# Moving ScalarE's steps, the diagonals and two of thirteen E halves between engines in a two-layer graph network

**Profiler page.** The page is one execution under the profiler, slowest core; times in us unless marked ns, Lnnn a source line. Parts: engine busy times, 40 slices in busy tenths (PEclk is TensorE's granted clock), DMA queues, the critical chain, the costliest instruction groups (busy, mean ns, idle before and its releaser), DMA issues.

```text
span 710.9 us, 13491 instructions
## 1 busy us (share of the span) xinstructions
PE 630.8 (89%) x5335; PEld 523.4 (74%) x5335; DVE 442.2 (62%) x921; ACT 364.9 (51%) x877; POOL 237.1 (33%) x326
## 2 busy tenths in 40 slices
PE   5879999997979797979797989798999979999994
PEld 4456778876868686868686867676777868888884
DVE  3688757986868686868686868685756333132221
ACT  2467757575858585858585848484846200000000
POOL 3326233432323232324241417421212344342422
PEclk9899999999999999999999999999999989999998
DMA  8808363754444453545454443400001055555631
GB/s 207 155 1 188 104 95 47 162 142 61 124 63 126 62 132 58 124 66 128 67 116 77 106 88 45 52 2 1 1 1 47 1 203 184 169 172 167 181 105 30
DMA packets 38550, 68.63 MB, mean 97 GB/s; under 512 B 3159, under 2 KB 30809, under 8 KB 37079
## 3 DMA queue, kind: packets, MB, share of 16 engines
q0 software_dynamic: 28544, 22.15, 21.4%
q1 hardware_dynamic: 7906, 41.68, 18.0%
q10 hardware_dynamic: 2037, 3.94, 2.2%
HBM read 67.74 MB, written 22.15 MB: 126 GB/s over the span
## 4 chain that ended last, share of the span: by engine, by line
PE 52%; ACT 20%; DVE 17%; issue 8%; DMA 1%; SPq 0%; POOL 0%; DVEq 0%; ACTq 0%; POOLq 0%
DVE Z L934 8%; ACT Z L473 8%; ACT Z L482 8%; PE accA L739 7%; PE accA L738 7%; PE accA L667 6%; PE accA L666 6%; PE accE L687 4%; PE accE L689 4%; PE accE L688 4%; PE accE L738 3%; PE accE L739 3%; DVE adjT L926 2%; ACT ub L495 2%; PE tp L594 2%
## 5 line engine op out<-in xcount | busy, mean ns | idle before, releaser
L687 PE MATMUL accE<-HI,Z 128*128 128x257 f16 x676 | 185.1, 274 | 50.9 <-DVE E L940 48.9
L934 DVE TENSOR_TENSOR Z<-adjT,Z 128x512 f32<-128x512 bf16 x169 | 130.3, 771 | 103.5 <-ACT Z L482 102.2
L689 PE MATMUL accE<-HI,E 128*128 128x257 f16 x676 | 184.0, 272 | 0.0
L688 PE MATMUL accE<-LO,Z 128*128 128x256 f16 x676 | 183.9, 272 | 0.0
L667 PE MATMUL accA<-LO,adjT 128*128 128x258 f16 x676 | 153.6, 272 | 0.0
L666 PE MATMUL accA<-HI,adjT 128*128 128x258 f16 x676 | 153.5, 272 | 0.0
L482 ACT ACTIVATE Z<-Z,sr 128x256 f32<-128x256 f32 x338 | 150.5, 499 | 0.2
L473 ACT ACTIVATE Z<-LO,sr 128x256 f32<-128x256 f32 x338 | 150.6, 499 | 0.0
L940 DVE TENSOR_TENSOR E<-Z 128x512 bf16<-128x512 f32 x169 | 125.6, 743 | 5.8
L687 PEld LDWEIGHTS accE<-HI,Z 128*128 128x128 bf16 x676 | 65.7, 97 | 79.6 <-DVE E L940 68.0
L738 PE MATMUL accA<-HI,adjT 128*128 128x257 f16 x468 | 103.5, 273 | 0.0
(11 more groups left out here) (116 smaller groups left out, 790.0 us busy)
## 6 DMA issues: line engine op xcount, KB each, us to landing
adjT_store<-adjT SPq DMA_DIRECT2D x11, 1664.0 KB, 6.7
adjT<-adjT_store SPq DMA_DIRECT2D x11, 896.0 KB, 4.7
stage<-in_adj_dram POOLq DMA_DIRECT2D x48, 192.0 KB, 5.1
adjT<-adjT_store SPq DMA_DIRECT2D x11, 768.0 KB, 6.3
stage<-in_adj_dram POOLq DMA_DIRECT2D x36, 224.0 KB, 7.9
out_dram<-late ACTq DMA_DIRECT2D x12, 256.0 KB
stage<-in_adj_dram POOLq DMA_DIRECT2D x12, 223.5 KB, 9.4
xs<-in_x_dram SPq DMA_DIRECT2D x5, 256.0 KB, 5.3
```

Of the source, the lines that this page charges most:

```text
L687: pe.matmul(dst[:, 0:D + 1], zhi, HI[:, t, 0:D + 1], start=(t == 0), stop=False)
L688: pe.matmul(dst[:, 0:D], zhi, LO[:, t, 0:D], start=False, stop=False)
L689: ins = pe.matmul(dst[:, 0:D + 1], zlo, HI[:, t, 0:D + 1], start=False, stop=(t == TILES - 1))
L934: dve.tensor_tensor(Z[:, n % RING], rows, Z[:, n % RING], ALU.mult).then_inc(mask_ok, 1)
```

**Starting point.**

| what | value |
|---|---|
| time, median of 3 runs (lowest, highest) | 709.06 us (709.0, 711.53) |
| the profiled execution: its time, its span | 712.7 us, 710.9 us |
| TensorE matmul busy | 630.8 us (89%) |
| VectorE busy | 442.2 us (62%) |
| ScalarE busy | 364.9 us (51%) |
| GpSimd busy | 237.1 us (33%) |
| mean granted TensorE clock | 0.988 of full speed |

**Task.**

```
deg = max((adj != 0).sum(-1), 1)
h = relu(layernorm(x))
# layer 0: attention over the neighbours, and a gated sum
g = h @ W_sa
s = (g @ a_left)[:, None] + (g @ a_right)[None, :]
e = where(adj != 0, exp(-leaky_relu(s, 0.01)), 0)
x_a = (e / (e.sum(1) + 1e-5)) @ g
x_b = adj @ (h @ W_g) + b_g
gate_k = sigmoid([adj @ h, h] @ W_k.T + b_k)          # k = a, b
x = x + sigmoid(gate_a * x_a + gate_b * x_b)
# layer 1: mean over the neighbours with a self term
h = relu(layernorm(x))
x = x + relu((((adj + I) @ h) / deg + h) @ W1 + b1)
```

**Modification.** Four things are done. ScalarE's steps for earlier stages move to other units: `norm1` into the next stage, `turned1` from unit 5 to 9, `half_tanh` from 6 to 7, `gate_exp` from 8 to 9, `gated_b` from 10 to 12, and `first_halves1` by one stage, to unit 6. TensorE's `turn1` goes to the end of the stage before and `dense1` from unit 7 to 11, and VectorE's steps shift to match. GpSimd makes `E2` of units 3 and 9 of stages 1 to 12 in place of VectorE. In the prologue GpSimd makes the diagonals and the two scaled score columns of every step in place of VectorE, VectorE computes the weight scales ahead of the mean subtraction, and the order of TensorE's first steps and fillers follows that; ScalarE copies the left scores after its leaky step instead of before it. At the end the order of the first pooled products changes a little.

```diff
     LAG = 6
+    GPS_UNITS = (3, 9)
...
         e2_ok = sem("e2_ok")
+        e2g_ok = sem("e2g_ok")
         unit_done = sem("unit_done")
...
+        def made_by_gps(m, u):
+            return 0 if m == 0 else (m - 1) * len(GPS_UNITS) + sum(1 for g in GPS_UNITS if g <= u)
+        def made_by_vector(m, u):
+            return m * PAIRS + u + 1 - made_by_gps(m, u)
         block = ctx.enter_context(nc.Block())
...
+            def score_parts(i):
+                pool.wait_ge(srw_ok, i + 1)
+                tiles = slice(2 * i, 2 * i + 2)
+                if i >= 1:
+                    pool.wait_ge(wide, i)
+                for e in range(2):
+                    ins = pool.tensor_scalar(diag[:, e], ident[:], srw[:, 2 * i + e, 3:4], None, ALU.mult)
+                ins.then_inc(diag_ok, 1)
+                pool.tensor_scalar(sr99[:, tiles], srw[:, tiles, 0], 1.0 - SLOPE, None, ALU.mult).then_inc(sr99_ok, 1)
+                pool.tensor_scalar(sr01[:, tiles], srw[:, tiles, 0], -SLOPE, None, ALU.mult).then_inc(sr99_ok, 1)
             def gate_columns(i):
...
             for s in range(PAIRS):
+                score_parts(s)
                 if s in (0, 1, 4):
...
+            def split_gps(m, u):
+                n = m * PAIRS + u
+                pool.wait_ge(mask_ok, n + 1)
+                hi = Z[:, n % RING].bitcast(BF16).rearrange("p v (i w) -> p v i w", w=2)[:, :, :, 1]
+                pool.tensor_tensor(E2[:, n % RING], Z[:, n % RING], hi, ALU.subtract).then_inc(e2g_ok, 1)
             def one_column(m):
...
             for m in range(1, PAIRS):
+                split_gps(m, GPS_UNITS[0])
                 residual(m - 1)
...
                     load_adj(m + 3, 0)
+                split_gps(m, GPS_UNITS[1])
                 inv_std1(m - 1)
...
                     first_halves(s)
-                    left(s)
                 if 0 <= s - 3 < PAIRS:
                     leaky(0, s - 3)
+                if s < PAIRS:
+                    left(s)
                 if s == 5:
...
                 for u in range(PAIRS + 1):
-                    if u == 6:
+                    if u == 1 and m >= 2:
+                        norm1(m - 2)
+                    if u == 6 and m >= 3:
+                        first_halves1(m - 3)
+                    if u == 7:
                         half_tanh(m - 1)
-                    if u == 8:
+                    if u == 9:
                         gate_exp(m)
-                    if u == 10:
+                        if m >= 2:
+                            turned1(m - 2)
+                    if u == 12:
                         gated_b(m)
-                    if u == 5 and m >= 2:
-                        turned1(m - 2)
-                    if u == 11 and m >= 2:
-                        first_halves1(m - 2)
                     if u < PAIRS:
...
                         expo(m, u - 1)
-                norm1(m - 1)
+            norm1(LAST - 1)
+            first_halves1(LAST - 2)
+            half_tanh(LAST)
             turned1(LAST - 1)
-            half_tanh(LAST)
             first_halves1(LAST - 1)
...
                 n = m * PAIRS + u
-                pe.wait_ge(e2_ok, n + 1)
+                if m >= 1 and u in GPS_UNITS:
+                    pe.wait_ge(e2g_ok, made_by_gps(m, u))
+                else:
+                    pe.wait_ge(e2_ok, made_by_vector(m, u))
                 if n == 0:
...
             keep_busy(16)
+            turn_weights()
+            keep_busy(10)
+            spread_weights(0, 3, 1)
+            keep_busy(10)
             turn(0)
-            turn_weights()
-            keep_busy(12)
+            keep_busy(6)
             turn(1)
-            keep_busy(8)
-            spread_weights(0, 3, 1)
-            keep_busy(8)
             project(0)
-            keep_busy(8)
             for s in range(PAIRS):
                 dense(s)
+                if s < 2:
+                    keep_busy(4)
                 widen(s)
...
                         neighbours(m + 1, u - LAG)
-                    if m >= 2 and u == 1:
-                        turn1(m - 2)
-                    if m >= 2 and u == 7:
+                    if m >= 2 and u == 11:
                         dense1(m - 2)
...
                     neighbours(m + 1, u)
+                turn1(m - 1)
...
                     pooled(0, u - 4)
-                if u == 1:
-                    turn1(LAST - 2)
-                if u == 7:
+                if u == 11:
                     dense1(LAST - 2)
+            pooled(0, 9)
             turn1(LAST - 1)
-            pooled(0, 9)
-            pooled(0, 10)
-            for u in range(3):
+            for u in range(4):
                 pooled(1, u)
             dense1(LAST - 1)
-            for u in range(3, 11):
+            for u in range(4, 10):
                 pooled(1, u)
+            pooled(0, LAST - 2)
+            pooled(1, LAST - 2)
             turn1(LAST)
...
                                   bass.AP(bias6[:].tensor, 0, [[6, P], [0, 2], [1, 6]]), ALU.add).then_inc(srw_ok, 1)
-                dve.tensor_scalar(sr99[:, 2 * i:2 * i + 2], taken[:, :, 0], 1.0 - SLOPE, None,
-                                  ALU.mult).then_inc(sr99_ok, 1)
-                dve.tensor_scalar(sr01[:, 2 * i:2 * i + 2], taken[:, :, 0], -SLOPE, None,
-                                  ALU.mult).then_inc(sr99_ok, 1)
-                dve.wait_ge(srw_ok, i + 1)
-                if i >= 1:
-                    dve.wait_ge(wide, i)
-                for e in range(2):
-                    ins = dve.tensor_scalar(diag[:, e], ident[:], srw[:, 2 * i + e, 3:4], None, ALU.mult)
-                ins.then_inc(diag_ok, 1)
...
-            row_stats(0)
-            row_stats(1)
-            minus_mean(0)
-            minus_mean(1)
             gate_weights()
...
             largest(0, 3, 1)
+            row_stats(0)
+            scales(0, 3, 1)
+            minus_mean(0)
+            row_stats(1)
             score_weights()
-            scales(0, 3, 1)
-            turned_second(0)
+            minus_mean(1)
             second_weights(0)
             second_weights(1)
+            turned_second(0)
             row_stats(2)
...
                             turn_adj(2, 1)
-                    if u == 6 and m >= 2:
-                        turned_second1(m - 2)
-                    if u == 7:
+                    if u == 6:
                         gate_args(m)
-                        if m + 2 < PAIRS:
-                            turn_adj(m + 2, 0)
+                    if u == 7 and m >= 3:
+                        second_halves1(m - 3)
+                    if u == 8 and m + 2 < PAIRS:
+                        turn_adj(m + 2, 0)
                     if u == 9:
                         gates(m)
+                    if u == 10:
                         row_stats1(m - 1)
-                    if u == 11:
+                        if m >= 2:
+                            turned_second1(m - 2)
+                    if u == 12:
                         minus_mean1(m - 1)
-                    if u == 12 and m >= 2:
-                        second_halves1(m - 2)
                     mask(m, u)
-                    split(m, u)
+                    if u not in GPS_UNITS:
+                        split(m, u)
                 if m + 2 < PAIRS:
                     turn_adj(m + 2, 1)
+            row_sums(LAST)
+            second_halves1(LAST - 2)
             turned_second1(LAST - 1)
-            row_sums(LAST)
+            row_stats1(LAST)
             second_halves1(LAST - 1)
-            row_stats1(LAST)
             minus_mean1(LAST)
```

**Effect.** Change in run time: -7.9%.

| what | before | after |
|---|---|---|
| time, median of 4 runs (lowest, highest) | 709.08 us (709.0, 711.53) | 653.13 us (650.9, 657.51) |
| ratio to before, 95% interval | | 0.921 (0.916 to 0.927) |
| span of the profiled execution | 710.9 us | 649.1 us |
| first product of stage 1's units starts at | 128.6 us | 129.9 us |
| stages 1 to 12, to the start of the last such product | 421.6 us | 358.7 us |

The lower half of the table is read from the start times of the E products (`accE<-HI,E`) in the two traces. All of the gain, 62.9 us of the profiled executions, lies in stages 1 to 12; in these two traces the stretch ahead of stage 1 became 1.3 us longer, and the end is what it was. The profiled execution of before took 712.7 us where its median is 709.1, and that of after 650.9 us where its median is 653.1, so the medians show 56 us and the spans 62.

A forecast was written before the change was run, and what follows sets the result against it. The prediction took TensorE as the fullest engine in the attention stages, waiting 48.4 us for VectorE's E halves. Its sum was 709.1 - 42 (stages) - 3 (prologue) = 664 us, between 655 and 682 us.

The forecast's parts named there:

- late by order and not by volume: Attention stages: VectorE, busy 25.1 of 32 us, is no bottleneck by volume; its E halves come late because of order.
- stood still for the turned tile and the gates: Attention stages: ScalarE waits 77.4 us for the turned tile, 33.6 for gates' arguments, 23.7 for the gate scale.
- the size of the stages' gain: Attention stages: 40 to 46 of TensorE's 48.4 us of waits for E halves go; 42 us in the sum.
- The prologue, forecast to give 3 us: Prologue: taking diagonals and score columns from VectorE, and earlier scales, gives 3 to 4 us; 3 us in the sum.
- GpSimd's two E halves: Attention stages: they relieve VectorE of about 1.5 us a stage, not on the path once the order is right.
- wait up to 4.2 us a stage: Unit 9's E half behind GpSimd's DMA issues: if met whole in 12 stages, 50 us added, 714 us; slower 0.04.
- The relief: Attention stages: GpSimd's two E halves take about 1.5 us a stage from VectorE.

**Why the gain was larger than predicted.**

**The main cause, and it was foreseen in kind.** The prediction said that the stages were late by order and not by volume, and that ScalarE stood still for the turned tile and the gates. That holds. The cause is one of these steps: ScalarE's `turned1` stood at its unit 5 and waited for TensorE's `turn1` behind unit 1, so that ScalarE could be only four units ahead where the buffers allow eight. The chain of waits of the kernel before shows it, with start, length and what:

```profile
306.92 0.45 PE tp L594 x4
307.42 0.47 issue
307.88 0.90 ACT Z L473 x2
308.78 0.80 ACT Z L482 x2
309.58 0.52 ACT wx L502
310.10 0.80 ACT Z L473 x2
310.89 0.81 ACT Z L482 x2
...
327.23 0.70 DVE E L940
327.98 0.28 PE accE L687
...
342.92 0.45 PE tp L594 x4
```

TensorE turns the tile, ScalarE goes on only then, and 20 us of ScalarE and VectorE work are chained behind it, while TensorE, which needs 12 products of 0.11 us for a unit, stops ahead of six or seven of a stage's 13 units. The next turning comes 342.92 - 306.92 = 36.0 us later. With this path alone moved the kernel took 650.3 us against 709.6, and the stages gained 57.8 us of the 62.9; with all of the change except this path it took 722.7 us. The path was moved as a whole: `turned1` and `turn1`, with `dense1`, `first_halves1` and `norm1`. The waits for the gates were the smaller part of what was foreseen: with the turned tile's path alone moved they were as long as before, 57.9 us, and a stage still took 30.5 us, so all the rest of the change was worth at most the other 5.1 us of the stages. In the kernel after, ScalarE's copy of the turned tile comes every 30.33 us:

```profile
253.66 0.57 ACT L545 ACTIVATE hTh<-tp 128x512 f16<-128x512 f32 x1
...
283.99 0.57 ACT L545 ACTIVATE hTh<-tp 128x512 f16<-128x512 f32 x1
```

**The step that failed: the size of the stages' gain, 42 us forecast, 62.9 us measured.** The prediction expected 40 to 46 us to go of the 48.4 us that the profile gives as TensorE's waits for E, and took no other loss into its sum. Both halves of that were wrong. First, nothing was left over: after the change TensorE has 0.9 us of such waits. Second, the listed waits aren't all of the loss. These are rows of the kernel before around one wait, with start, length, what, and the idle time before it:

```profile
309.72 0.27 PE L689 MATMUL accE<-HI,E 128*128 128x257 f16 x1
311.40 0.28 PE L687 MATMUL accE<-HI,Z 128*128 128x257 f16 x1 [1.41 <-DVE E L940]
311.52 0.27 PE L688 MATMUL accE<-LO,Z 128*128 128x256 f16 x1
```

A product is shown with 0.27 us, but in a stream the next one starts 0.11 us after it. At the wait the starts are 1.68 us apart, so 1.57 us are lost, and 1.41 are listed: the other 0.16 us are the last product running out, and they count as busy. A stop shorter than that isn't listed at all. Summed over the start times (a stop is two starts over 0.3 us apart) there were 77 stops in stages 1 to 12 that lost 63.3 us, of which the profile lists some 51 as idle; after the change 2 stops lost 1.2 us. The difference, 62.1 us, is nearly all of the stages' gain of 62.9 us. So of the 21 us that the term was too small, some 6 are listed waits that it left standing (48.4 - 42) and some 12 are losses that the profile counts as busy (63.3 - 51). The Trainium skill, page "TensorE: Matmul & The Clock Gate", section "Single matmul latency", has a formula that gives an estimate of (398 + 257) / 2.4 = 273 ns for an isolated product of 257 columns; that page's step "NX overlap" has back-to-back products spaced by their columns alone, by estimate 257 / 2.4 = 107 ns here. The traces show 272 to 274 ns and 110 ns, which agrees. Only the 110 ns are a check: the profile models the ends of products, while the start times, from which the lost time is summed, are read.

A better size could have been had without the waits. A stage has 13 units of 12 + 8 products, 4 transposes and 12 products of `dense1`: 260 and 12 products of 0.11 us and 0.45 us make 30.4 us. The chain above gives 36.0 us for a stage, so 5.6 us a stage was to be had, 67 us in twelve, and less in the first and the last stage (31.5 and 29.2 us before, 29.8 and 25.1 after).

**The prologue, forecast to give 3 us, cost time.** The prediction argued that VectorE was busy for 19.0 of 20 us there, and that taking the diagonals and score columns from it, with the weight scales earlier, would give 3 us. VectorE was relieved, to 15.0 us, but TensorE waits there for a small product's diagonal, the one that spreads the scores, and that diagonal now takes longer and starts later. Of GpSimd's and VectorE's diagonals, kernel after and before, the shortest, median and longest in ns:

```profile
L347 POOL TENSOR_SCALAR diag<-ident,srw x26: 592/607/1041, 24.4 to 104.0; 128x128 f32<-128x128 f32 x26
```

```profile
L902 DVE TENSOR_SCALAR diag<-ident,srw x26: 264/278/389, 23.5 to 102.2; 128x128 f32<-128x128 f32 x26
```

TensorE waited 7.2 us for these diagonals, where it had waited 3.6 us for VectorE's before. With only the diagonals and score columns back on VectorE the kernel took 645.7 us instead of 653.1, and its runs lay within 645.4 to 646.3 us where those of the change spread over 650.9 to 657.5. A lower clock may have a part in it, but the traces do not settle that. With GpSimd's diagonals the mean granted clock of the first 60 us was 0.91, 0.83 and 0.86 in three traces whose prologues are the same, and stage 1 began at 129.9, 133.6 and 137.9 us, so the lowest mean does not go with the latest start; in the last of these the clock was 0.95 from 60 to 130 us too. With VectorE's diagonals and the old order it was 0.94 in four traces, of which three began stage 1 at 124.2 to 124.5 us and the kernel before at 128.6 us: its clock was at 1.2 GHz from 28 to 35 us, that of the others from 9 to 16 us. With only the diagonals and score columns moved back it was 0.91, and stage 1 still began at 123.7 us. So how the 7 us divide between the later diagonals, the score columns and the clock stays open. The introduction of the Trainium skill's page "GPSIMD Engine Reference" calls VectorE roughly 2x faster at elementwise arithmetic; for this operation the traces show 607 against 278 ns, 2.2 times, and for an E half 1040 against 692, 1.5 times.

**GpSimd's two E halves: off the path, as predicted.** With them alone added to the kernel before it took 709.7 us, ratio 1.001; without them the changed kernel kept its stage of 30.3 us. The prediction feared that TensorE would wait up to 4.2 us a stage for the E half of unit 9 behind GpSimd's DMA issues; in the changed kernel its waits for GpSimd's halves came to 0.9 us in all. Only with the turned tile's path put back did one such wait reach 4.0 us. The relief was smaller than the 1.5 us a stage forecast: from 130 to 480 us VectorE was busy for 317.1 us without them and 304.9 us with them, 12.2 us in 11.5 stages, about 1 us a stage. It hardly matters, since VectorE has room.

**What follows for the sum.** The forecast was 709.1 - 42 - 3 = 664 us. By the medians it was about 63 us from the stages and some 7 us lost in the prologue: 709.1 - 63 + 7 = 653 us, and with the old prologue put back in the changed kernel 646.1 us = 709.1 - 63. So the stages' term was 21 us too small and the prologue's was wrong by some 10 us the other way. The two errors partly cancelled, and that the time fell only 2 us below the range of 655 to 682 us is luck: with the stages' term alone put right, the sum would have been 643 us, 10 us from the measured time on the other side.

**What to carry to other kernels.**

Where N buffers lie between a producer and a consumer, a side step in the producer's list ahead of its unit u that waits for what the consumer does behind its unit j costs no lead if u - j is N or more. Here it was 5 - 1 = 4 for the turned tile with N = 8, and four buffers were of no use; after the change it is 10, counted over the stage's end. This follows from the order of the lists; no distance between 4 and 10 was run for the turned tile. Where the consumer is the fullest engine, size such a gain by the period, measured by two equal events a stage apart, less the consumer's own instructions at their streaming pace, and not by the listed waits; it is an upper bound. An engine that is busy all the time isn't for that reason on the path: before moving its work, look at who waits for the very operation that is moved, and whether the engine that takes it is slower at it.

**What the runs showed of the hardware.**

- VectorE's two unit operations stretch while GpSimd computes. In the stages of the kernel before an E half took 0.692 us on average in the 126 cases without a GpSimd arithmetic operation beside it, none of them over 0.694 us, and 0.98 us on average in the 27 with one. The rows of VectorE and GpSimd in one stretch:

```profile
310.19 0.62 POOL L374 TENSOR_SCALAR wx<-wx 128x512 f32<-128x512 f32 x1 [10.14 <-ACT wx L502]
310.33 1.01 DVE L940 TENSOR_TENSOR E<-Z 128x512 bf16<-128x512 f32 x1
...
310.89 1.58 POOL L377 TENSOR_TENSOR xs<-xs,wx 128x512 f32<-128x512 f32 x1
...
311.73 1.30 DVE L934 TENSOR_TENSOR Z<-adjT,Z 128x512 f32<-128x512 bf16 x1 [0.38 <-ACT Z L482]
```

  The Trainium skill's page "GPSIMD Engine Reference", section "Specifications", says that the two share their SBUF interfaces, with contention where VectorE has two inputs in SBUF; both operations here have, and the trace agrees.
- Many short waits of TensorE in the stages, each of at most 1.6 us, left its clock at 1.00 in the kernel before (about 4 us of listed waits a stage). In the run with the turned tile's path put back, where eight waits at a stage's start reached 2.0 us and one in a stage 4.0 us, it fell to 1.2 GHz behind six of the eight and at the one of 4.0 us; over 350 us it was 0.97 on average.
